# Cross attention of a decoder layer: the probabilities' high halves move from POOL to ACT, the weights' halves move to POOL, blank rows and casting copies are spread out

**Profile.** One profiled execution on the slowest core, in us unless ns is written; L12 is line 12 of the kernel. 1 busy time (PEld: TensorE's weight loads), 2 busy tenths in 40 slices (PEclk: granted clock), 3 DMA queues, 4 the chain that ended last, 5 costly groups with the idle time before them and its releaser, 6 DMA issues. The chain is left out here.

```text
span 648.6 us, 9434 instructions
## 1 busy us (share of the span) xinstructions
PE 536.0 (83%) x3110; PEld 380.9 (59%) x3113; DVE 451.3 (70%) x897; ACT 258.3 (40%) x572; POOL 298.8 (46%) x351
## 2 busy tenths in 40 slices
PE   5889999999993777987656997686968698899995
PEld 5557667676772455765434765455745475698442
DVE  6476888968748679566735665875674798658673
ACT  3246426255553334343422343444343443422340
POOL 0778425555414276226434215673235454446460
PEclk9899999999995899997867997898998799969999
DMA  8885467674513536449999749756549235923827
GB/s 251 226 289 159 180 178 260 185 212 168 180 69 96 119 73 119 81 89 233 209 238 205 116 109 201 156 102 110 102 105 233 62 73 97 386 66 88 196 98 243
DMA packets 137077, 103.12 MB, mean 159 GB/s; under 512 B 109956, under 2 KB 119974, under 8 KB 136134
## 3 DMA queue, kind: packets, MB, share of 16 engines
q1 hardware_dynamic: 133782, 89.95, 54.3%
q0 software_dynamic: 2224, 10.73, 7.9%
q10 hardware_dynamic: 1024, 1.84, 0.8%
HBM read 62.06 MB, written 28.24 MB: 139 GB/s over the span
## 5 line engine op out<-in xcount | busy, mean ns | idle before, releaser
L1967 POOL TENSOR_TENSOR xsplit<-xexp,erec 128x375 f16<-128x375 f32 x112 | 96.1, 879 | 200.1 <-DVE erec L1622 190.4
L1629 DVE SCALAR_TENSOR_TENSOR xsplit<-xexp,erec,xsplit 128x375 f16<-128x375 f32 x112 | 111.0, 1009 | 24.5 <-POOL xsplit L1967 24.4
L1236 ACT ACTIVATE xexp<-s_ps,nmax 128x375 f32<-128x375 f32 x112 | 64.1, 572 | 128.2 <-DVE nmax L1614 128.1
L62 PE MATMUL k_ps<-ow,ctx_hl 128*112 128x512 f32 x128 | 56.8, 444 | 27.7 <-DVE ctx_hl L1608 18.6
L62 PE MATMUL k_ps<-pt,kvn 125*128 125x448 f16 x96 | 38.3, 399 | 41.6 <-DMA pt<-xsplit 41.4
L1614 DVE TENSOR_REDUCE nmax<-s_ps 128x1 f32<-128x375 f32 x112 | 59.5, 539 | 4.9 <-PE s_ps L64 4.8
L62 PE MATMUL s_ps<-kvt,qt_hl 128*128 128x376 f32 x112 | 45.8, 409 | 9.0 <-ACT xexp L1236 8.7
L63 PE MATMUL k_ps<-ow,ctx_hl 128*112 128x512 f32 x128 | 52.2, 408 | 0.0
L64 PE MATMUL k_ps<-ow,ctx_hl 128*112 128x512 f32 x128 | 52.2, 408 | 0.0
L62 PEld LDWEIGHTS k_ps<-ow,ctx_hl 128*112 128x112 f32 x128 | 24.0, 188 | 39.8 <-issue 19.7
L1952 POOL TENSOR_TENSOR prob<-prob,rec 112x1792 f32<-112x1792 f32 x8 | 25.5, 3185 | 45.0 <-DVE rec L1531 45.0
(11 more groups left out here) (360 smaller groups left out, 1385.7 us busy)
## 6 DMA issues: line engine op xcount, KB each, us to landing
ow_raw<-ow_dram SPq DMA_DIRECT2D x16, 512.0 KB, 4.9
w<-w_dram SPq DMA_DIRECT2D x6, 1024.0 KB, 10.2
raw_b<-in_raw SPq DMA_DIRECT2D x8, 640.0 KB, 5.8
raw_m<-in_raw SPq DMA_DIRECT2D x8, 576.0 KB, 4.5
raw_q<-in_raw SPq DMA_DIRECT2D x8, 512.0 KB, 7.8
ow_dram<-bw_sb SPq DMA_DIRECT2D x8, 512.0 KB, 5.9
qw_raw<-aw_dram SPq DMA_DIRECT2D x16, 256.0 KB, 3.4
w_dram<-in_w POOLq DMA_DIRECT2D x8, 512.0 KB, 5.8
```

The source lines that it names most:

```text
L62: pe.matmul(out, a_hl[0], b_hl[0], start=start, stop=False, skip_group_check=True)
L1236: act.activation(xexp[g % EXPS][:, 0:L], s_bank(n, k)[:, 0:L], ACT.Exp, bias=nmax[:, z, col], accum_out=esum[:, z, col]).then_inc(xexp_don ...
L1629: dve.scalar_tensor_tensor(split[g % SPLITS][:, 1, :, 0:LP], xexp[g % EXPS][:, 0:L].rearrange("t (c l) -> t c l", c=LC), erec[:, z, col], ...
L1967: pool.tensor_tensor(split[g % SPLITS][:, 0, :, 0:LP], xexp[g % EXPS][:, 0:L].rearrange("t (c l) -> t c l", c=LC), erec[:, z, col].unsquee ...
```

**Starting point.**

- median of 3 runs (lowest, highest): 649.55 us (646.79, 649.91)
- the profiled execution's own time: 650.42 us
- its span: 648.6 us, mean granted TensorE clock 0.925
- busy: PE, PEld, DVE, ACT, POOL: 536.0, 380.9, 451.3, 258.3, 298.8 us
- tiles of the cross attention (first to last exponential): 183.2 to 543.3 us
- 306 to 354 us: PE busy, DMA share: 29.58 of 48 us, 0.79 to 1.30 in six parts of 8 us
- DMA kinds issued in 290 to 350 us: 7 + 7 blank stores (384 and 256 KB), 3 casting copies (512 KB), 18 turns of tiles

**Computes.**

```python
# x: (8, 112, 512); ctx: (8, 375, 128); H = 16 heads, K = 128, D_C = 128, D_CQ = 384, R = 64
def _L0_xattn_ref(hidden_q, kv_c, Wq, w_kc_q, w_kc_kv, W_qr, W_kr, Wo):
    q_hk = (hidden_q @ Wq.T).reshape(b, s, H, K)
    q_big = jnp.einsum('bshk,hkq->bshq', q_hk, w_kc_q)
    kv_rope = kv_c * cos[None] + _rotate_half(kv_c) * sin[None]
    q_r = jnp.einsum('bshq,hqr->bhsr', q_big, W_qr)
    k_r = jnp.einsum('bld,hdr->bhlr', kv_rope, W_kr)
    scores = jnp.einsum('bhsr,bhlr->bhsl', q_r, k_r)
    attn = jax.nn.softmax(scores, axis=-1)
    ctx_c = jnp.einsum('bhsl,bld->bhsd', attn, kv_rope)
    ctx_lat = jnp.einsum('bhsd,hkd->bshk', ctx_c, w_kc_kv)
    return ctx_lat.reshape(b, s, H * K) @ Wo.T
...
x = x + _L0_attn_ref(_layernorm(x), ...)
x = x + _L0_xattn_ref(_layernorm(x), ctx_512, ...)
x = x + _L0_ffn_ref(_layernorm(x), ...)   # 8 experts, top 2, weights cast to bf16, and a shared expert
```

**Modification.**

- ACT writes the high half of each probability tile (`split_highs`: a copy with a scale per row), at fixed places between its exponentials; POOL's `x_normalise` (112 instructions) is gone.
- From turn 1 on POOL makes the high half of `qw` and `ow` too, and of the shared expert's weights; its subtractions are cut in two. ACT's 12 + 12 + 3 copies for these are gone, and `ow2`'s low half moves from DVE to POOL. In turn 0 ACT still makes the high halves.
- The zero rows are laid in steps 5, 6 and 7, before tiles 2, 4 and 6. Four casting copies are issued in the self attention, the other six in the odd steps 1 to 11, each once the step's scores are done.

```diff
+    BLANK_AT = tuple((n, k) for n in range(5, 8) for k in (2, 4, 6))[0:BLANKS]
+    LATE_CASTS = tuple(range(4, EXPERTS + 2))
...
-                if n == 5 and k >= 4:
-                    lay_blank(k - 4)
-                if n == 6 and k >= 3:
-                    lay_blank(k)
+                if (n, k) in BLANK_AT:
+                    lay_blank(BLANK_AT.index((n, k)))
...
+            def split_highs(n, k):
+
+                g = TILES * n + k
+                z, col = stat(n, k)
+                act.wait_ge(xrec_done, g + 1)
+                landed(act, g - SPLITS)
+                act.activation(split[g % SPLITS][:, 0, :, 0:LP], xexp[g % EXPS][:, 0:L].rearrange("t (c l) -> t c l", c=LC),
+                               ACT.Copy, scale=erec[:, z, col]).then_inc(split_high, 1)
...
             def later_step(n):
-                u, s = n // HALF, n % HALF
                 exps(n, 0)
-                if s == 1 and u:
-                    out_weights_high(u, 1)
+                for k in range(4, TILES):
+                    split_highs(n - 1, k)
                 context_split_high(n)
                 exps(n, 1)
...
                 x_context_high(n, 0)
-                if s >= 2:
-                    x_query_weights_high(u + 1, 2 * (s - 2))
                 if n > 1:
+                    split_highs(n, 0)
+                    split_highs(n, 1)
                     exps(n, 2)
                     exps(n, 3)
                 exps(n, 4)
-                if s == 1:
-                    out_weights_high(u, 2)
                 route_part(INSIDE.get(n, ()))
+                split_highs(n, 2)
+                split_highs(n, 3)
                 exps(n, 5)
...
-            def x_normalise(n, k):
-                g = TILES * n + k
-                z, col = stat(n, k)
-                pool.wait_ge(xrec_done, g + 1)
-                landed(pool, g - SPLITS)
-                pool.tensor_tensor(split[g % SPLITS][:, 0, :, 0:LP], xexp[g % EXPS][:, 0:L].rearrange("t (c l) -> t c l", c=LC),
-                                   erec[:, z, col].unsqueeze(2).broadcast_to([128, LC, LP]), ALU.mult).then_inc(split_high, 1)
...
+            def in_parts(shape_of, sub, done):
+
+                for j in range(2):
+                    ins = pool.tensor_tensor(*(shape_of(v, j) for v in sub), ALU.subtract)
+                ins.then_inc(done, 1)
...
+            def split_out_weights(u, i):
+                pool.wait_ge(ow_loaded[i], 16 * u + 16)
+                pool.tensor_copy(ow[i][:, 0], ow_raw[i][:, 1]).then_inc(ow_high, 1)
+                pool.wait_ge(ow_high, ow_count(u, i))
+                in_parts(lambda v, j: v[:, j], (ow[i][:, 1], ow_raw[i][:, 1], ow[i][:, 0]), ow_low)
...
+                if s == 1 and u:
+                    for i in range(4):
+                        split_out_weights(u, i)
+                if s == 2:
+                    for i in range(2):
+                        split_query_weights(u + 1, i)
+                if n % 2 == 1 and n // 2 < len(LATE_CASTS):
+                    pool.wait_ge(xs_done, TILES * n)
+                    cast(LATE_CASTS[n // 2])
+                if s == 3:
+                    for i in range(2, 4):
+                        split_query_weights(u + 1, i)
+                if n >= STEPS - 3:
+                    split_shared(n - STEPS + 3)
```

More of the change, by code:

```diff
@@ L463, in attention @@
     qw_loaded, ow_loaded = ([sem(f"{w}_loaded{i}") for i in range(4)] for w in ("qw", "ow"))
-    qw_high, qw_low, ow_high, ow_low, ow2_low = sem("qw_high"), sem("qw_low"), sem("ow_high"), sem("ow_low"), sem("ow2_low")
+    qw_high, qw_low, ow_high, ow_low = sem("qw_high"), sem("qw_low"), sem("ow_high"), sem("ow_low")
     kv_loaded = [sem(f"kv_loaded{s}") for s in range(HALF)]
@@ L497, in ow_count @@
         return 4 * u + (0, 1, 3, 2)[i] + 1 if u == 0 else 4 * u + i + 1
-    def ow_low_count(u, i):
-        return 3 * u + (0, 1, None, 2)[i] + 1
     def use(n, name):
@@ L612, in loads_before @@
                     load_context(1, n - 5)
-                if n == 5 and k == 3:
+                if n == 5 and k == 1:
                     sp.wait_ge(blank_ready, SPLITS + 2)
                     lay_rest()
-                if n == 5 and k >= 4:
-                    lay_blank(k - 4)
-                if n == 6 and k >= 3:
-                    lay_blank(k)
+                if (n, k) in BLANK_AT:
+                    lay_blank(BLANK_AT.index((n, k)))
             load_x(0)
@@ L928, in x_project @@
                 q = i // 2
[L929 to L932, removed]
+                pe.wait_ge(ow_low, ow_count(m // HALF, i))
                 pe.wait_ge(xc_low, 2 * m + q + 1)
@@ L1259, in out_weights_high @@
                 act.copy(ow[i][:, 0], ow_raw[i][:, 1]).then_inc(ow_high, 1)
-            def shared_high(part):
-                act.wait_ge(sw_loaded if part else sd_loaded, 16)
-                act.copy(SHARED[part][1], SHARED[part][0]).then_inc(sh_high, 1)
             def tokens_high(b):
@@ L1306, in start_step @@
                 pair_high(n, 0)
+                split_highs(n - 1, 4)
                 pair_high(n, 1)
+                split_highs(n - 1, 5)
+                split_highs(n - 1, 6)
                 x_heads_high(n, 0)
@@ L1321, in start_step @@
                 x_context_high(n, 1)
+                split_highs(n, 2)
                 exps(n, 5)
+                split_highs(n, 3)
                 exps(n, 6)
-                out_weights_high(n // HALF, 0)
             def later_step(n):
-                u, s = n // HALF, n % HALF
                 exps(n, 0)
-                if s == 1 and u:
-                    out_weights_high(u, 1)
+                for k in range(4, TILES):
+                    split_highs(n - 1, k)
                 context_split_high(n)
@@ L1441, in _ @@
             x_heads_high(0, 3)
+            split_highs(0, 0)
+            split_highs(0, 1)
             exps(0, 3)
+            exps(0, 4)
+            split_highs(0, 2)
+            exps(0, 5)
             context_split_high(0)
-            for k in range(4, TILES):
-                exps(0, k)
+            split_highs(0, 3)
+            exps(0, 6)
+            out_weights_high(0, 2)
             for n in range(1, STEPS):
@@ L1630, in split_lows @@
                                          erec[:, z, col], split[g % SPLITS][:, 0, :, 0:LP], ALU.mult, ALU.subtract).then_inc(split_low, 1)
-            def out_weights_low(u, i):
-                dve.wait_ge(ow_high, ow_count(u, i))
-                dve.tensor_tensor(ow[i][:, 1], ow_raw[i][:, 1], ow[i][:, 0], ALU.subtract).then_inc(ow2_low, 1)
             def x_add(m):
@@ L1786, in later_step @@
                 split_lows(n, 3)
-                if n % HALF == 1:
-                    out_weights_low(n // HALF, 2)
                 x_context_low(n, 1)
@@ L1978, in out_weights_low, with split_query_weights, split_shared @@
                 pool.tensor_tensor(ow[i][:, 1], ow_raw[i][:, 1], ow[i][:, 0], ALU.subtract).then_inc(ow_low, 1)
-            def shared_low(part):
+            def in_parts(shape_of, sub, done):
+                for j in range(2):
+                    ins = pool.tensor_tensor(*(shape_of(v, j) for v in sub), ALU.subtract)
+                ins.then_inc(done, 1)
+            def split_query_weights(u, i):
+                if u < TURNS:
+                    pool.wait_ge(qw_loaded[i], 32 * u + 32)
+                    pool.tensor_copy(qw[:, i, 0, :], qw_raw[:, i, 1, :]).then_inc(qw_high, 1)
+                    pool.wait_ge(qw_high, qw_count(u, i))
+                    h = (C + XD) // 2
+                    in_parts(lambda v, j: v[:, j * h:(j + 1) * h], (qw[:, i, 1, :], qw_raw[:, i, 1, :], qw[:, i, 0, :]), qw_low)
+            def split_out_weights(u, i):
[3 more added lines that the diff above has]
+                in_parts(lambda v, j: v[:, j], (ow[i][:, 1], ow_raw[i][:, 1], ow[i][:, 0]), ow_low)
+            def split_shared(part):
+                raw, high, low = SHARED[part]
+                pool.wait_ge(sw_loaded if part else sd_loaded, 16)
+                pool.tensor_copy(high, raw).then_inc(sh_high, 1)
                 pool.wait_ge(sh_high, part + 1)
-                raw, high, low = SHARED[part]
-                pool.tensor_tensor(low, raw, high, ALU.subtract).then_inc(sh_low, 1)
+                in_parts(lambda v, j: v[:, j * v.shape[1] // 2:(j + 1) * v.shape[1] // 2], (low, raw, high), sh_low)
             def lay_blank():
@@ L2011, in first_half_ends, with cast @@
                 own.link(pool.tensor_copy(ends[:, 0, :], n_f[0:1, :]))
+            def cast(z):
+                if z < EXPERTS:
+                    pool.dma_start(w13_dram[z], a["w13"][z]).then_inc(w_cast, 16)
+                else:
+                    es = slice((z - EXPERTS) * EXPERTS // 2, (z - EXPERTS + 1) * EXPERTS // 2)
+                    pool.dma_start(w2_dram[:, es], a["w2"][:, es]).then_inc(w_cast, 16)
             def first_root(b0, b1):
@@ L2032, in _ @@
                 normalise(i, 0)
+                if i >= 2:
```

(18 more changed lines are left out.)

**Outcome.** Change in run time: -3.9%.

The kernel after takes 625.7 us (median of 10 runs, 619.74 to 629.87) against 649.46 us for the kernel before (10 runs beside them): ratio 0.9612, 95% interval 0.9578 to 0.9645. The profiled execution of after is one of its slower ones, 632.16 us with a span of 630.3 us, so differences of a few us between traces are read with care.

What follows compares the result with a forecast made beforehand. No engine was held full in the cross attention; TensorE idled about 80 of 363 us, mostly behind DVE, slowed by POOL. DVE's 12 us plus 6 us for spreading gave about 18 us, so 632 us, between 616 and 646.

Steps and rivals of the forecast that it cites:

- ACT's price: Cross attention: 112 scaled copies at 0.61 us cost ACT some 68 us, less about 25 us of weight copies leaving it.
- DVE's relief: Cross attention: DVE gets back up to 44 us, less what POOL's 27 extra weight copies take; 25 to 30 us net.
- I take 12 us of that for the end: Cross attention: of DVE's 25 to 30 us net, 12 us shorten the kernel, as DVE is not always on the path.
- The forecast's way to the other side: Cross attention: ACT holds high halves behind late scores, turned tiles land later; about 656 us, chance of slower 0.06.
- The spreading: Between 306 and 354 us: spreading stores and casting copies shortens a jam where PE idles 18 of 48 us; 6 us.
- DVE is the engine behind both: Cross attention: DVE causes TensorE's waits for turned probabilities (41.4 us) and for the projected context's low half (18.6 us).

**Why the prediction was right, and where it was not.**

The forecast was 632 us, between 616 and 646, and faster; measured were 625.7 us against 649.5. Its direction and range held. Its sum did not describe where the time came from.

The main cause: the change takes the probabilities' high halves off POOL, the waits for the out weights' loads off ACT, and casting copies out of the turned tiles' way, and these pay far more together than apart. The measured times show it. The high halves moved to ACT and nothing else: 649.3 us. Everything but that move: 646.6 us. Everything but the spreading of stores and casting copies: 640.1 us. Only the spreading: 642.5 us. All of it: 625.7 us. With the rest in place the move of the high halves is worth 21 us; alone it is worth nothing. One reason for that is measured: ACT stands in its queue for the out weights' loads, and with the 12 copies that wait for them given back to ACT the kernel after takes 635.0 us, while idle copies of about the same time on ACT, without the waits, leave it at 626.5 us. How the rest of the 21 us divides between POOL's work beside DVE and POOL's place between the tiles was not taken apart. Two parts of the change were never run by themselves: the weights' high halves on POOL, and POOL's subtractions cut in two.

- ACT's price was right. A scaled copy was put at 0.61 us from the copy of the context rows; the 112 new ones took 0.60 us each, and ACT, busy for 177 of 342 us of the stage, had the room.
- DVE's relief came out at its forecast size, but not by its forecast sum. Expected were 44 us from POOL's high halves, less what POOL's extra copies would take, 25 to 30 us net; the low halves went from 111.0 to 81.2 us, 29.8 us less. With the high halves moved and nothing else they fell by only 17.9 us, to 93.1. The other 11.9 us came with the rest of the change, which gives POOL more to do and was to cost DVE something. The likely reason is that POOL's subtractions are cut in two, so that a low half beside one is held shorter: the longest took 2.40 us with the whole ones and 1.75 us with the halves. That the size came out is thus luck in part.
- The low halves are held by single instructions of POOL. The Trainium skill, on the page "SBUF — State Buffer", section "SBUF: two separate sides", says that a DVE operation with two inputs in SBUF and a GpSimd operation that reads SBUF take a shared port in turns, each for its whole instruction. The trace of the kernel before agrees: a low half took 0.60 us by itself and 2.46 us where it began 0.36 us into a 2.40 us subtraction on POOL, and ended 0.42 us behind it.
- What DVE's relief brings to the end was wrong as a term of its own. The step "I take 12 us of that for the end" failed: with the high halves moved alone DVE's low half fell to 0.85 us and the kernel took 649.3 us. The forecast's way to the other side, that ACT, in order, holds each high half back behind late scores, came in part and for another reason: ACT held them behind the out weights' loads, 27.1 us in that trace, once 8.1 us with two high halves right behind. TensorE's waits for turned tiles grew there from 41.4 to 50.1 us, while its idle time as a whole fell by 2 us and its busy time grew by 6 us at a lower granted clock. That the loads made the turned tiles later is not shown: with the same waits put back into the kernel after, the waits for turned tiles were 34.2 us against 39.7. The cost of POOL's work beside DVE is 5 to 7 us (654.0 against 649.3 us, ratios 1.0102 and 0.9993, when POOL did the same amount of idle work).
- What the forecast left out is the removal of ACT's wait. The 12 high halves of the out weights appeared in the sum only as ACT time that comes free. Given back to ACT in the kernel after, they cost about 9 us (635.0 us); the same time on ACT without the wait costs nothing clear of noise (626.5 us, ratio 0.9659 with an interval of 0.9576 to 0.9743, against 0.9612). TensorE's waits for the context's low half go with it in these kernels: 18.6 us before, 5.6 after, 17.4 with the out weights back on ACT, 3.6 with the idle copies in their place. They have other causes too: they were 10.4 us with the high halves moved alone, where ACT waited 27.1 us for loads, and 14.0 us with POOL doing the high halves and the weights, where ACT waited for none.
- The spreading was undersized and its reason was wrong. It was put at 6 us, for a jam of stores between 306 and 354 us. On the kernel before it gave 6 to 8 us, on the rest of the change some 15. Placing the blank stores, which made the jam, as before shows no cost (628.2 us), but they were issued within 32 us instead of 41, so what they cost in all was not tested. The casting copies are worth 10 to 12 us (637.4 us with one per step again, though the ratio's interval, 0.9675 to 0.9871, is wide); TensorE's waits for turned tiles were then 48.5 us instead of 40.4. In the same step the same work took 23.2 us with a 512 KB copy beside the turned tiles and 17.8 without. How much of it is four copies fewer in the stage and how much the wider gaps between the others was not taken apart; the gaps did not all get wide, as two pairs of copies are 15 and 13 us apart.
- The waits for turned tiles, which the forecast named first and put down to DVE, hardly moved (41.4 to 39.7 us in the stage), though DVE's low halves took 29.8 us less. The spreading alone, with DVE's low half nearly at its old mean (0.985 against 1.009 us), cut them to 35.1 us. So the step "DVE is the engine behind both" did not hold for this wait. The gain is in the waits for the context, 13 us less, and in small ones; 4 us were given back, as TensorE now waits 7.8 us instead of 3.9 for POOL's halves of `ow`.

That the total came within 7 us is luck. DVE's term of 12 us brought nothing by itself, the spreading brought some 9 us more than its term on top of the rest, and the 9 us of ACT's wait stood in no term. These sizes hold for the order in which the parts were put in or taken out, as parts that pay only together do not add up to one sum.

**What to carry to other kernels.**

In an engine's queue an instruction costs its own time and also the wait in front of it, paid by everything behind it; before work that every tile needs is added to a queue, look for instructions there that wait for loads, and move those to an engine with nothing urgent behind them. An offload that gives nothing alone can be what makes another one pay, so both are to be tried together before either is dropped. Of background transfers, put those into a stage without small, urgent transfers; which kind disturbs is a matter of measuring, as here placing the kind that made the fullest queues a little wider showed no gain. And look in the next trace where such transfers were really issued: behind other waits of their queue they can fall close together again.

**What was not expected of the hardware.**

POOL casts 128x1024 from float32 in 1.08 us, about as fast as ACT (1.04 us), but subtracts the same in 2.40 us whole or 2 times 1.38 us in halves. The price of a busy POOL is paid by DVE in single instructions: the timeline of the kernel after has two low halves in 2.28 us while POOL casts and subtracts, where two alone take 1.2.

```profile
310.50 1.04 POOL L1988 CAST ow<-ow_raw 128x1024 fp32r<-128x1024 f32 x1 [3.23 <-DMA ow_raw<-ow_dram]
...
311.18 2.28 DVE L1635 SCALAR_TENSOR_TENSOR xsplit<-xexp,erec,xsplit 128x375 f16<-128x375 f32 x2
...
311.62 2.97 POOL L1975 TENSOR_TENSOR ow<-ow_raw,ow 128x512 fp32r<-128x512 f32 x2
```

Seven blank stores of each kind, 640 KB a pair, issued within 32 us beside the turned tiles instead of within 41, made no difference that can be seen (628.2 against 625.7 us, ratio 0.9581 against 0.9612, with an interval of 0.9464 to 0.9697). Casting copies, DRAM to DRAM with a change of type, eight of 512 KB and two of 1024 KB, cost several us where they ran beside turned tiles (a step of 23.2 against 17.8 us), and nothing that can be seen in the self attention, where four of them left the stretch at 182.2 us against 183.2.
